# Node products of a graph layer: 128-column stationary blocks split into two halves of 64 that write the lower and the upper output partitions in turn

**Profile.** How to read it: one execution, slowest core, us unless ns; L and a number is a source line. 1 busy time by engine, 2 the same in 40 slices (tenths; PEclk the granted TensorE clock), 3 DMA queues, 4 the chain that set the end, 5 groups by cost and what they waited for, 6 DMA issues and landing times. The chain is left out here.

```text
span 889.7 us, 24737 instructions
## 1 busy us (share of the span) xinstructions
PE 795.1 (89%) x6433; PEld 667.6 (75%) x6434; DVE 785.9 (88%) x1346; ACT 685.6 (77%) x1669; POOL 486.3 (55%) x472
## 2 busy tenths in 40 slices
PE   1456889999999999999999999999999999999884
PEld 1244678878888788888888888888878888887774
DVE  8878999999999999999999999999999999999653
ACT  0026668888888888888888888888888888888665
POOL 7976686657457546645744754754664564540000
PEclk9988999999999999999999999999999999999998
DMA  2224698878888888777887888887877887885451
GB/s 60 92 76 130 160 185 181 198 170 174 183 181 190 175 170 193 173 172 178 179 182 175 174 182 172 182 177 175 193 175 163 190 173 174 177 178 98 89 103 37
DMA packets 290124, 142.14 MB, mean 160 GB/s; under 512 B 267807, under 2 KB 267935, under 8 KB 290083
## 3 DMA queue, kind: packets, MB, share of 16 engines
q1 hardware_dynamic: 222820, 103.15, 53.2%
q0 software_dynamic: 16464, 25.72, 13.6%
q10 hardware_dynamic: 50800, 12.80, 6.3%
HBM read 114.67 MB, written 26.89 MB: 159 GB/s over the span
## 5 line engine op out<-in xcount | busy, mean ns | idle before, releaser
L498 POOL DMA_INDIRECT XA<-in_x,idx x392 | 435.9, 1112 | 296.4 <-DMA idx<-in_src 184.7
L889 PE MATMUL pT<-RM,MM 128*128 128x192 f32 x784 | 199.0, 336 | 9.2 <-DVE Z L781 9.2
L890 PE MATMUL pT<-RF,MU 128*128 128x192 f32 x784 | 193.4, 329 | 0.0
L929 PE MATMUL pY<-WN,shared 128*128 128x64 f32 x784 | 156.3, 281 | 32.2 <-ACT shared L1003 31.4
L798 DVE TENSOR_TENSOR_SCAN MM<-EM,MM,pQ 128x512 f32<-128x512 bf16 x98 | 125.4, 1280 | 49.6 <-ACT SQ L1010 32.2
L929 PEld LDWEIGHTS pY<-WN,shared 128*128 128x128 f32 x784 | 118.4, 191 | 46.0 <-ACT shared L1003 44.6
L930 PE MATMUL pY<-WN,shared 128*128 128x64 f32 x784 | 151.6, 275 | 0.0
L889 PEld LDWEIGHTS pT<-RM,MM 128*128 128x128 f32 x784 | 134.9, 192 | 10.3 <-issue 10.2
L890 PEld LDWEIGHTS pT<-RF,MU 128*128 128x128 f32 x784 | 139.7, 192 | 0.0
L803 DVE TENSOR_TENSOR_SCAN SS<-EM,SS,SQ 128x512 f32<-128x512 bf16 x98 | 123.4, 1259 | 0.0
L930 PEld LDWEIGHTS pY<-WN,shared 128*128 128x128 f32 x784 | 119.0, 192 | 0.0
(11 more groups left out here) (214 smaller groups left out, 1188.7 us busy)
## 6 DMA issues: line engine op xcount, KB each, us to landing
EM<-mask_scratch SPq DMA_DIRECT2D x98, 512.0 KB, 4.2
win_all<-row_scratch SPq DMA_DIRECT2D x784, 29.8 KB
row_scratch<-R SPq DMA_DIRECT2D x98, 136.0 KB, 5.6
XT<-in_edge_attr POOLq DMA_DIRECT2D x49, 256.0 KB, 6.0
shared_x<-in_x SPq DMA_DIRECT2D x48, 256.0 KB
out<-shared ACTq DMA_DIRECT2D x48, 256.0 KB
XA<-in_x,idx POOLq DMA_INDIRECT x392
idx<-in_src SPq DMA_DIRECT2D x25, 8.0 KB, 1.7
```

The lines of the kernel that those rows point to most:

```text
L498: pool.indirect_dma_start(out=XA[t.slot][:, k, :], out_offset=None, in_=x[:, :], in_offset=bass.IndirectOffsetOnAxis(ap=idx[:, t.slot, k:k ...
L889: mm(o, MM[t.slot][:, at], RM[:, :, :].rearrange("p a b -> p (a b)"), start=(k % (K // 2) == 0), stop=False)
L890: mm(o, MU[t.slot][:, at], RF[:, :, :].rearrange("p a b -> p (a b)"), start=False, stop=False)
L929: mm(o, XNT[n.slot][:, 0, q, :], WN1[:, :], start=(q == 0), stop=False)
```

**Timings so far.**

| what | value |
|---|---|
| time, median of 3 | 891.32 us (890.58 to 893.85) |
| profiled execution, time and span | 891.71 us, 889.7 us |
| TensorE (PE) busy | 795.1 us, 89% |
| weight loads (PEld) busy | 667.6 us, 75% |
| VectorE (DVE) busy | 785.9 us, 88% |
| ScalarE (ACT) busy | 685.6 us, 77% |
| GpSimd (POOL) busy | 486.3 us, 55% |
| PE, DVE, ACT busy from 200 to 800 us | 97%, 92%, 86% |
| PE, DVE, ACT busy from 850 to 890 us | 63%, 44%, 58% |
| granted clock of TensorE from 110 to 850 us | 1.00 of full speed |
| eight node products of one step (L929 and L930) | from 456.06 to the next product's start at 457.89 us |
| steps from 200 to 800 us | 74, each about 8.1 us |

**Computes.**

```python
e = edge_attr @ W_e + b_e
m = concatenate([x[dst], x[src], e], -1) @ W_pre + b_pre       # one message per edge
# per destination node: mean, std, max and min of its messages, and deg
aggr = concatenate([mean, std, mx, mn], -1)
out = concatenate([aggr, aggr * (log_deg / avg_log), aggr * (avg_log / log_deg)], -1)
out = (concatenate([x, out], -1) @ W_post + b_post) @ W_lin + b_lin
return layernorm(x + out)
```

**Patch.** Each product of a tile with WN1 or WN2 becomes two: the stationary block's columns 0 to 63 write pY's partitions 0 to 63, and columns 64 to 127 write partitions 64 to 127, one after the other. Each group of 512 nodes then has 16 products with a 128x64 stationary block and a moving 128x64, where it had 8 with a 128x128 one. The order over q and over the two matrices, the waits and the signals stay.

```diff
                         for q in range(K):
-                            o = pY[:, q * F:(q + 1) * F]
-                            mm(o, XNT[n.slot][:, 0, q, :], WN1[:, :], start=(q == 0), stop=False)
-                            last = mm(o, XNT[n.slot][:, 1, q, :], WN2[:, :], start=False, stop=(q == K - 1))
+                            for u, w in ((0, WN1), (1, WN2)):
+                                for at in (0, HALF):
+                                    last = mm(pY[at:at + HALF, q * F:(q + 1) * F], XNT[n.slot][:, u, q, at:at + HALF], w[:, :],
+                                              start=(q == 0 and u == 0), stop=(q == K - 1 and u == 1))
                         last.then_inc(y_done, 1)
```

**Outcome.** About level: a run takes 0.33% less time than it did.

The kernel after the change takes 889.97 us, the kernel before beside it 893.36 us, each the median of 12 runs. By these medians an execution takes 3.4 us less, where 6.5 us less was forecast. The ratio over all runs is 0.9967, with a 95% interval of 0.9954 to 0.998. The profiled execution after took 887.8 us, with a span of 885.8 us.

A forecast was written before the change was run, and what follows sets the result against it. The prediction took a ScalarE-VectorE ring of 8.07 us to set the full steps, so only the drain gains: 2.4 + 3.3 + 0.8 = 6.5 us, thus 884.8 us. It predicted 885 us, range 879 to 890 us.

The forecast's parts named there:

- Off the path in the full steps: Full steps: TensorE's 0.8 us less per step only lengthens its wait for XNT; 200 to 800 us keep their length.
- a ring of ScalarE and VectorE: Full steps: ScalarE's and VectorE's queues wait for each other; 4.35 + 3.72 = 8.07 us, the whole step.
- The cheaper products: Node products on TensorE: 32 new instructions take 1.0 to 1.2 us where eight old ones hold it 1.83 us.
- The rival: Node products: accumulating pairs do not overlap, 32 at some 0.085 us take 2.7 us; 949 us; slower by over 0.5%: 0.06.
- The gain of the drain: Last steps: shorter node products save 2.4 + 3.3 + 0.8 = 6.5 us.
- three steps that still have edge products: Drain: VectorE waits 1.68 us for TensorE there; each step gives 0.8 us, 2.4 us together.
- seven later ones: Late drain: each step gives some 0.47 us before the scaling of pN's data binds, 3.3 us together.
- The last interval: End of the drain: the last group's products give 0.8 us.

**Why the prediction was wrong in its size.**

**Off the path in the full steps: right.** I had said that the full steps would not get shorter, because a ring of ScalarE and VectorE sets them: the two wait for each other in turn, and the intervals of 4.35 and 3.72 us between their instructions make up the whole step. The node products' time on TensorE fell from 1.83 to 1.08 us a step, TensorE's wait for ScalarE's copy of their input (XNT) rose from 0.26 to 0.83 us, and the step stayed at 8.07 us (8.073 and 8.068). With halves in the loop alone the kernel took 1.0015 of the kernel before (1.0002 to 1.0028). With ScalarE's square of the means moved out of the ring, the kernel with whole blocks fell from 892.05 to 862.72 us and TensorE was busy all the time: the ring was the limit. This is the main reason why 62 us less of TensorE's busy time move the end by only 3.4 us.

**The cheaper products: right.** I had taken their cost from the picks (the one-hot products just ahead of them), which already used 64-column blocks in alternating halves, and had 1.0 to 1.2 us; they hold TensorE for 1.08 us. That is 0.034 us an instruction. The rival, that accumulating pairs would not overlap and would cost some 0.085 us each (a price that no row had shown), did not come.

**The gain of the drain: too large.** This is the step that failed. For the drain, the last steps, in which fewer and fewer stages run, I had summed 6.5 us: 0.8 us for each of three steps that still have edge products, 0.47 us for each of seven later ones, 0.8 us for the last. The drain gave 2.4 us (57.21 to 54.85 us, between VectorE's node sums). The steps with edge products came out as forecast in size, but there were four, not three: 0.79, 0.74, 0.72 and 0.70 us, 2.95 together, where I had 2.4. The last interval gave 0.79, where I had 0.8, but only because it made up for part of a delay; where the window loads held up nothing it gave 0.54. The term that failed is that of the late steps between them, for which I had 3.3 us: there are six such intervals, and they gave 0.52, 0.52, 0.17 and 0.17 us and then lost 2.39 and 0.37, which makes 1.4 us lost instead of 3.3 gained.

**What took it back: a chain that I had not put among the limits.** The windows of rows for the last groups are loaded by SyncE's queue after the last store of rows. In the kernel before, VectorE's use of the last of them at 868.99 us waited for nothing, and my sum had no term for them. In the changed kernel VectorE waited 1.7 and 4.1 us for those loads, and TensorE, idle for 3.1 us behind that, ran its next work at half clock (picks 1.16 us for 0.69, products 1.98 for 1.15). I had looked at which wait ends last before the change, but not how much later each transfer could come before it would be the last. With half of the windows of the last two groups left out, the changed kernel took 0.993 of the kernel before (0.9911 to 0.995), 6.3 us less, while the same omission without the change gave 1.0005 (0.9989 to 1.002). So the loads, with the low clock behind them, are shown to be what ate the difference.

Two things met there. The shorter steps want the last windows sooner: with half of the loads left out VectorE used them 17.5 us after the last store of rows, without a wait. This alone cost little: with halves outside the loop alone the steps of the drain are as short, the last windows were there after 18.3 and 18.6 us, VectorE waited 0.7 and 1.0 us, and 6 us of gain were left. The larger part is that with halves everywhere the same windows came only after 22.0 us, in both traces, later even than the kernel before used them (20.0 us after the store).

**The forecast size is in part luck.** With half of the loads left out, 6.3 us were gained, and the intervals of the drain give the same without the low clock: 2.95 us in the four with edge products and 3.3 us in the seven behind them. My 6.5 us had 2.4 and 4.1 there. One step too few with edge products and too much for the late ones nearly cancel.

**Where the gain lies: in the drain, as forecast.** With halves outside the loop alone (steps 0 to 19 and 92 to 114 of 115) the kernel took 0.9928 and 0.9929 of the kernel before in two measurements: 6 us, nearly the forecast gain. In their traces the drain took 52.55 and 51.27 us instead of 57.21.

**TensorE's clock takes a share that I had at zero.** Ahead of the first step of the drain the shorter products lengthen TensorE's wait from 1.44 to 1.98 us. After 1.44 us the granted clock stayed at 1.00 in all three traces that have that wait. After 1.98 us it fell in three of the five traces that have this wait: to a mean of 0.58, 0.66 and 0.71 of full speed over the next 3.8 to 5.8 us, and the step took 1.2 to 1.7 us longer. After 3.1 to 3.2 us idle late in the drain it fell in all three traces that have that wait, to a mean of 0.61, 0.61 and 0.50 over the next 4 to 5 us. The two levels are 2.4 and 1.2 GHz. The Trainium skill (TensorE: Matmul & The Clock Gate, What's actually happening) names the same two states, idle at 4/8 and busy at 8/8, and the traces agree: the granted clock was 1.00 ahead of these waits and 0.50 behind the one of 3.2 us. The Trainium skill says there too that the point at which the clock rises in a kernel varies from run to run. Here it is the fall that varied: the same wait of 1.98 us met with both outcomes.

**What stays open.** Why the loads come some 3.5 us later with halves everywhere (22.0 us after the store, in both traces) than with halves outside the loop alone (18.3 and 18.6 us) is not settled. SyncE's instructions are the same in both. Part of it, 1.7 us, is there when the first of the last sixteen loads is issued. Slow issues in SyncE's queue fall together with packets of the instruction queue, as the traces show; that these packets, and the loop's halves that may shift them, are the cause is argued, not shown. Nor is the 0.15% that halves in the loop alone seem to cost seen in a trace.

**What to carry to other kernels.**

Before a saving on one engine is counted, find the ring that sets the step by adding the intervals between the two engines that wait for each other; if they make up the whole step, a third engine's time is off the path, whatever its busy share (TensorE's was 89% here). Where the saving is on the path, as in a drain, ask of each transfer how much slack it has left, not only whether something waits for it now: here the window loads had been in time, and took back some 3 of 6 us. Read that slack again in the trace after the change, since the transfers themselves can move: these came 2 us later after their store than the kernel before had used them. A shorter TensorE stage also lengthens the idle time ahead of it, here from 1.44 to 1.98 us, and in three of five traces the clock fell behind that.

**What the runs showed of the hardware that was not expected.**

- An issue in SyncE's queue takes some 0.33 us as a rule, but a few take 0.9 to 2.0 us, and nearly all of those fall together with a packet of the instruction queue. After the first 100 us the kernel before has 12 issues of over 0.9 us, and each has a 16 KB packet of the instruction queue q8 under way during it or at most 1.5 us ahead of it; in the kernel after it is 12 of 13. The queue has more of them with halves, as the page rows of the kernel after show (17 before):

```profile
q8 instruction: 20, 0.33, 0.2%
q14 instruction: 24, 0.19, 0.1%
```

- Half-width blocks that alternate between the output halves issue in 0.034 us per instruction, against 0.114 us for whole ones with the same 64 moving columns, also when they accumulate. So twice the instructions took 59% of the time (1.08 of 1.83 us).
